# Two relational sweeps of a graph kernel: from two banks in turn to a program with a period of four steps

### What is the reference?

```python
def rgcn_conv(x, W, root, b, src, dst, etype):
    H = jnp.einsum('nd,rde->rne', x, W)
    msg = H[etype, src]
    seg = etype * N_NODES + dst
    deg = jax.ops.segment_sum(jnp.ones((src.shape[0],), x.dtype), seg, num_segments=R * N_NODES)
    norm = jnp.where(deg > 0, 1.0 / jnp.maximum(deg, 1.0), 0.0)
    msg = msg * norm[seg][:, None]
    agg = jax.ops.segment_sum(msg, dst, num_segments=N_NODES)
    return agg + x @ root + b

h = rgcn_conv(x, W1, root1, b1, src, dst, edge_type)
h = jax.nn.relu(h)
out = rgcn_conv(h, W2, root2, b2, src, dst, edge_type)
```

### What does the change do?

The two relational sweeps leave `sweep_pairs` and get a program of their own, `sweep_typed`. Four banks (0, 1, 4, 5) take the turned rows, so that a turn needs the scan of four steps before. ScalarE scales the rows in place, in `GP`, three steps in a row. TensorE's order in the fourth step is look-up, weights, the turns of the next three steps, and only then the turn back; in the other three steps it only turns back. VectorE makes all five groups of comparisons in the fourth step: the last two of this look-up and, around `sort_kinds`, the first three of the next one. Places in the ring of `onehot` run on from one look-up to the next. The types' norms get semaphores of their own. At the start of a sweep ScalarE scales three steps, and only then makes the bf16 pieces of the table.

```diff
-        def sweep_pairs(table, idx_dram, per, scale=False, side={}, look=None, every=0, pieces=None, weights=None):
+        def sweep_pairs(table, idx_dram, per, side={}, look=None, every=0, pieces=None):
...
+        def sweep_typed(table, idx_dram, look, pieces, weights):
+            per, every, full = BODY, 4, 16 * 2 * CPB
+            n_look = per // every
+            is_look = lambda u: u % every == every - 1
+            fetched = [u for u in range(per) if not is_look(u)]
+            slot = lambda u: fetched.index(u % per)
+            banks = (ps[0], ps[1], ps[4], ps[5])
+            ring_slot = lambda u, c: (u // every * CHUNKS + c) % OHR
...
+            def ahead(do, i, u, *rest):
+                do(i + u // per, u % per, *rest)
+            with nc.Block() as block:
+                @block.sync
+                def _(sp):
...
+                    def body(i, u, left):
+                        if u % 2 == 0 and left >= 4 and not (isinstance(i, int) and i == 0 and u < 2):
+                            n = u - 2 if is_look(u - 1) else u - 1
+                            s = gathered[slot(n)]
+                            gated(sp, s, landed(s, i, n, per, full))
+                            j = (u // 2 + 2) % 3
+                            sp.dma_start(idx[:, j, :], idx_dram[i * (per // 2) + u // 2 + 2]).then_inc(idx_in[j], 16)
+                        if u % every == 0 and left >= every - 1:
+                            l = u // every
+                            gated(sp, onehot_up, group(onehot_up, i, l - n_look, 0, CHUNKS))
+                            sp.dma_start(src_rows[l].rearrange("p (h e) -> p h e", h=2),
+                                         src2[i * per + u + every - 1].unsqueeze(0).to_broadcast([NP, 2, BLK])
+                                         ).then_inc(src_in[l], 16)
+                            gated(sp, sorted_up, group(sorted_up, i, l - n_look, 0, 1))
+                            for h in range(2):
+                                sp.dma_start(kinds[l][h * D:(h + 1) * D], norm2[i * per + u + every - 1, h].unsqueeze(0)
+                                             .to_broadcast([D, R4, BLK])).then_inc(kinds_at[l], 16)
+                        gated(sp, scanned, through(scanned, i, u + 1 - FLAGS))
+                        sp.dma_start(hold[:, u % FLAGS, :], hold2[i * per + u].unsqueeze(1).to_broadcast([2, D, BLK])
+                                     ).then_inc(flag_in[u % FLAGS], 16)
+                    all_blocks(sp, body, count=HALF)
...
+                @block.gpsimd
+                def _(g):
+                    def body(i, u, left):
+                        if u % 2 == 0:
+                            s = idx_in[u // 2 % 3]
+                            gated(g, s, landed(s, i, u, 6))
+                        if is_look(u):
+                            return
+                        gated(g, turned_, through(turned_, i, u + 1 - per))
+                        for c in range(CPB):
+                            for h in range(2):
+                                q = (u % 2 * 2 + h) * CPB + c
+                                g.indirect_dma_start(GP[:, slot(u), c, h, :], None, table,
+                                                     bass.IndirectOffsetOnAxis(ap=idx[:, u // 2 % 3, q:q + 1], axis=0)
+                                                     ).then_inc(gathered[slot(u)], 16)
+                    all_blocks(g, body, count=HALF)
+                @block.tensor
+                def _(pe):
+                    def look_up(i, u):
+                        gated(pe, sorted_up, group(sorted_up, i, u // every - 1, 0, 1))
+                        for c in range(CHUNKS):
+                            wait_for(pe, onehot_up, group(onehot_up, i, u // every, c, CHUNKS))
+                            for k in range(CHUNK):
+                                for t in range(3):
+                                    for h in range(2):
+                                        last = pe.matmul(ps[3][h * D:(h + 1) * D, :], pieces[:, c * CHUNK + k, t, :],
+                                                         onehot[:, ring_slot(u, c), k, h * BLK:(h + 1) * BLK],
+                                                         start=c + k + t == 0, stop=c + k + t == CHUNKS + CHUNK)
+                            last.then_inc(looked if c < CHUNKS - 1 else found, 1)
+                    def apply_kinds(i, u):
+                        wait_for(pe, sorted_up, group(sorted_up, i, u // every, 0, 1))
+                        gated(pe, scanned, through(scanned, i, u + 1 - every))
+                        for t in range(R4):
+                            last = pe.matmul(banks[u % 4][:, :], diag[:, t, :], sorted_[:, t, :], start=t == 0, stop=t == R4 - 1)
+                        last.then_inc(turned_, 1)
+                    def turn(i, u):
+                        wait_for(pe, scaled, through(scaled, i, u + 1))
+                        gated(pe, scanned, through(scanned, i, u + 1 - every))
+                        for c in range(CPB):
+                            last = pe.transpose(banks[u % 4][:, c:BLK:CPB], GP[:, slot(u), c].rearrange("p h f -> p (h f)"),
+                                                ident[:, :])
+                        last.then_inc(turned_, 1)
+                    def turn_back(i, u):
+                        wait_for(pe, scanned, through(scanned, i, u + 1))
+                        gated(pe, copied, through(copied, i, u - 1))
+                        for c in range(CPB):
+                            last = pe.transpose(ps[6 + u % 2][:, c * 128:(c + 1) * 128], run[:, u % 2, c:BLK:CPB], ident[:, :])
+                        last.then_inc(backt, 1)
+                    def body(i, u, left):
+                        if is_look(u):
+                            look_up(i, u)
+                            apply_kinds(i, u)
+                            for n in range(1, every):
+                                if left >= n:
+                                    ahead(turn, i, u + n)
+                        turn_back(i, u)
+                    pe.wait_ge(split_act, sent[split_act.num] + 3)
+                    pe.wait_ge(diag_in, sent[diag_in.num] + 32)
+                    for u in range(every - 1):
+                        turn(0, u)
+                    all_blocks(pe, body, count=HALF)
+                @block.vector
+                def _(v):
+                    L = dve_line
+                    L.step(v, v.memset(run[:, :, :], 0.0))
...
+                    def match(i, u, c):
+                        l = u // every
+                        if c == 0:
+                            wait_for(v, src_in[l], landed(src_in[l], i, l, n_look, 16, n_look))
+                            wait_for(v, onehot_up, group(onehot_up, i, l - 1, CHUNKS - 1, CHUNKS))
+                            v.tensor_copy(src_ps, src_rows[l].bitcast(F32)).then_inc(src_up, 1)
+                            wait_for(v, src_up, group(src_up, i, l, 0, 1))
+                        if c == 2:
+                            wait_for(v, found, group(found, i, l - 1, 0, 1))
+                        else:
+                            lo, co = (l - 1, c + 2) if c < 2 else (l, c - OHR)
+                            wait_for(v, looked, group(looked, i, lo, co, CHUNKS - 1))
+                        for k in range(CHUNK):
+                            n = c * CHUNK + k
+                            ins = v.tensor_scalar(onehot[:, ring_slot(u, c), k, :], src_ps.bitcast(I16), node_no[0:NP, n:n + 1],
+                                                  None, ALU.is_equal)
+                        ins.then_inc(onehot_up, 1)
+                    def sort_kinds(i, u):
+                        l = u // every
+                        wait_for(v, found, group(found, i, l, 0, 1))
+                        wait_for(v, kinds_at[l], landed(kinds_at[l], i, l, n_look, 32, n_look))
+                        wait_for(v, turned_, through(turned_, i, u + 1 - every))
+                        for t in range(R4):
+                            ins = v.tensor_tensor(sorted_[:, t, :], ps[3][:, :], kinds[l][:, t, :], ALU.mult)
+                        ins.then_inc(sorted_up, 1)
+                    def scan(i, u):
+                        wait_for(v, turned_, through(turned_, i, u + 1))
+                        s = flag_in[u % FLAGS]
+                        wait_for(v, s, landed(s, i, u, FLAGS))
+                        wait_for(v, scanned, through(scanned, i, u))
+                        wait_for(v, backt, through(backt, i, u - 1))
+                        v.tensor_tensor_scan(run[:, u % 2, :], hold[:, u % FLAGS, :], banks[u % 4][:, :],
+                                             run[:, (u + 1) % 2, BLK - 1:BLK], ALU.mult, ALU.add).then_inc(scanned, 1)
+                    def body(i, u, left):
+                        if is_look(u):
+                            for c in range(OHR, CHUNKS):
+                                match(i, u, c)
```

(113 more changed lines are left out.)

17 lines of the change are left out of this document (2 added, 15 removed).

### Where does the old version spend its time?

The page is one execution under the profiler, slowest core; times in us unless marked ns, Lnnn a source line. Parts: engine busy times, 40 slices in busy tenths (PEclk is TensorE's granted clock), DMA queues, the critical chain, the costliest instruction groups (busy, mean ns, idle before and its releaser), DMA issues. The chain is left out here.

```text
span 6674.8 us, 93840 instructions
## 1 busy us (share of the span) xinstructions
PE 4703.3 (70%) x25732; PEld 2386.7 (36%) x25732; DVE 4144.2 (62%) x5449; ACT 1050.9 (16%) x2570; POOL 4156.6 (62%) x4319
## 2 busy tenths in 40 slices
PE   4686585777775767765767674667777364999996
PEld 2343242444443334333333342222222252333332
DVE  6888875677755666654666662444444686666665
ACT  0000001000012222222222221111111121222221
POOL 5566544777747756536756533777777136777776
PEclk9888786888867888886888885555555585555555
DMA  5454241444425444424544433545454393444443
GB/s 113 112 153 116 80 107 44 86 87 92 84 66 108 104 96 102 94 61 102 107 98 98 96 73 100 127 115 131 127 130 128 81 303 90 111 111 111 110 111 86
DMA packets 813392, 709.50 MB, mean 106 GB/s; under 512 B 327091, under 2 KB 708038, under 8 KB 809036
## 3 DMA queue, kind: packets, MB, share of 16 engines
q1 hardware_dynamic: 370760, 307.07, 17.7%
q0 software_dynamic: 163392, 179.39, 15.7%
q10 hardware_dynamic: 279092, 221.24, 10.2%
HBM read 458.15 MB, written 248.73 MB: 106 GB/s over the span
## 5 line engine op out<-in xcount | busy, mean ns | idle before, releaser
L1010 POOL DMA_INDIRECT G<-tab_d,idx x2368 | 2295.9, 970 | 1342.0 <-issue 767.7
L1102 DVE TENSOR_SCALAR work<-ps,node_no 125x1024 bf16<-125x1024 int16 x2700 | 1816.6, 740 | 791.1 <-PE ps L1029 788.6
L716 POOL DMA_INDIRECT G<-tab_d,idx x1616 | 1544.0, 955 | 520.3 <-issue 488.6
L1029 PE MATMUL ps<-work,PB 125*64 125x512 bf16 x11250 | 1328.0, 400 | 0.0
L1029 PEld LDWEIGHTS ps<-work,PB 125*64 125x64 bf16 x11250 | 649.9, 116 | 666.9 <-issue 142.8
L1163 ACT ACTIVATE O<-ps 128x512 f32<-128x512 f32 x404 | 241.3, 597 | 3020.8 <-PE ps L1065 2958.9
L813 DVE TENSOR_TENSOR work<-ps,work 76x512 f32<-76x512 f32 (+1 forms) x404 | 276.6, 685 | 624.0 <-PE ps L740 583.6
L1133 DVE TENSOR_TENSOR_SCAN run<-hold,run,ps 128x512 f32<-128x512 bf16 x404 | 513.6, 1271 | 234.0 <-PE ps L1039 198.7
L740 PE MATMUL ps<-ident,G 128*76 128x128 f32 (+1 forms) x1616 | 417.0, 413 | 330.8 <-DMA G<-tab_d,idx 256.2
L1065 PE MATMUL ps<-ident,run 128*128 128x128 f32 x1616 | 355.7, 357 | 406.6 <-DVE run L1133 397.5
L1029 PE MATMUL ps<-work,node_tiles 125*64 125x512 bf16 x4950 | 596.7, 407 | 0.0
(11 more groups left out here) (282 smaller groups left out, 3406.5 us busy)
## 6 DMA issues: line engine op xcount, KB each, us to landing
scan_d<-O ACTq DMA_DIRECT2D x505, 256.0 KB
G<-tab_d,idx POOLq DMA_INDIRECT x3984
work<-spread_d SPq DMA_DIRECT2D x404, 152.0 KB
hold<-hold_d SPq DMA_DIRECT2D x404, 128.0 KB
PC<-norm_d SPq DMA_DIRECT2D x68, 512.0 KB
spread_d<-PC ACTq DMA_DIRECT2D x28, 1152.0 KB
msg_d<-G ACTq DMA_DIRECT2D x202, 128.0 KB, 2.3
G<-msg_d SPq DMA_DIRECT2D x101, 256.0 KB, 7.6
```

Of the source, the lines that this page charges most:

```text
L716: g.indirect_dma_start(G[:, u, c, 0:width], None, table, bass.IndirectOffsetOnAxis(ap=idx[:, u // GRP, q:q + 1], axis=0)).then_inc(gathere ...
L1010: g.indirect_dma_start(GP[:, slot(u), c, h, :], None, table, bass.IndirectOffsetOnAxis(ap=idx[:, u // 2 % 3, q:q + 1], axis=0)).then_inc(g ...
L1029: last = pe.matmul(bank[h * D:(h + 1) * D, :], pieces[:, c * CHUNK + k, t, :], onehot[:, c % OHR, k, h * BLK:(h + 1) * BLK], start=c + k + ...
L1102: ins = v.tensor_scalar(onehot[:, c % OHR, k, :], src_ps.bitcast(I16), node_no[0:NP, n:n + 1], None, ALU.is_equal)
```

### How fast was the old version?

| What | Value |
|---|---|
| measured time, median of three | 6679.32 us |
| the profiled execution, its own time | 6676.5 us |
| its span | 6674.8 us |
| busy over the whole span: PE / DVE / ACT / POOL | 70% / 62% / 16% / 62% |
| granted TensorE clock, mean, of full speed | 0.709 |
| from 2400 to 2500 us, in the first relational sweep: PE / DVE / ACT / POOL busy | 70.5 / 69.1 / 22.7 / 59.2 us |
| granted TensorE clock in that stretch | 0.88 |
| five comparisons in line 1102 (one group) | 3.36 to 3.39 us |
| copy of the sources, line 1091 | 0.69 us |
| one scan, line 1133 | 1.27 us |
| four turns back, line 1065 | 0.72 to 1.06 us |
| the eight matmul passes of line 1039 in the first fourth step of the sweep | 5.24 us |
| bf16 pieces of the table, lines 1173 and 1082, from first start to last end | 8.45 us |

### What did the forecast say?

It took a chain passing between TensorE, VectorE and ScalarE as the bound. Shorter periods save 24 x (37.2 - 32.7) = 109 us a sweep, the start costs about 22: net 87, 175 for two, giving 6505 us, range 6440 to 6600.

### Faster or slower?

Faster: a run takes 2.2% less time than it did.

The changed kernel took 6537.02 us, the median of four runs (6525.65 to 6540.61), against 6679.94 us of four runs of the kernel before: a ratio of 0.9784 (95% interval 0.9772 to 0.9796), 143 us less. The forecast was 6505 us with a range from 6440 to 6600.

What follows compares the result with a forecast made beforehand.

Steps and rivals of the forecast that it cites:

- What bounds the kernel: a chain across engines, not a busy one: Relational sweeps: a period of four steps, 37.2 us, is a chain passing between TensorE, VectorE and ScalarE; no engine fills it.
- the three gathered steps wait for scaled rows and for the bank: In each period, three steps wait for ScalarE to scale rows and for the bank: the remaining 13 us.
- GpSimd's 30 us of gathers per period as a floor: Behind the chain, GpSimd issues 24 gathers per period at 1.25 us, 30 us, which the change leaves.
- A period of 32 us by durations, 32.7 us with some of the lower clock: New period from the look-up's start: weights end at 25.2 us, turns and scans about 32; 32.7 with some lower clock.
- 218 had been counted: Saving from shorter periods: 24 x (37.2 - 32.7) = 109 us a sweep, in two sweeps.
- A later start, 22 us per sweep: Sweep start: three gathered steps at 10 us precede the table's pieces, three comparison groups the first scan; about 22 us more.
- Nothing was counted for the end of a sweep: The prediction's sum has terms for the periods and the start of each sweep, none for its end.
- The way to a slower kernel: Longer wait ahead of the weights drops TensorE to low clock: period 38 us, about 6760 us; slower given 0.07.

### Why the prediction came close, and which steps were off

The main cause of the measured gain of 143 us: between the scans of the three gathered steps two chains ran side by side before, ScalarE's copy and scaling ahead of each turn on one side and VectorE's group of comparisons on the other, some 4.5 to 5.5 us a step each, and the change takes both away at once. The period of four steps fell from 37.6 to 33.7 us. Putting the scaling back between the copies, with the comparisons left in their new place, gave a period of 39.2 to 39.8 us and 6800.6 us; the same kernel with only the scaling ahead again, 6380.2 us. Putting two groups of comparisons back between the scans, with the scaling left ahead, gave 38.4 to 38.6 us and 6755.9 us. Either chain alone eats the gain. The part of the period that the chains fill, from the end of the weights to the next look-up, took 13.4 us on average before and 6.9 us after; it took 13.2 us with the scaling back and 12.9 us with the comparisons back.

The steps of the prediction in turn:

- *What bounds the kernel: a chain across engines, not a busy one; the three gathered steps wait for scaled rows and for the bank.* The chain was right, and incomplete: the comparisons between the scans were a second chain of equal weight that the prediction did not name, although its sum used the new order in which they are gone. The bank was overrated: with two banks in place of four the kernel took 6550.6 us, 13.5 us more, as the waits for them added about 0.9 us a period and a faster look-up hid part of that.
- *GpSimd's 30 us of gathers per period as a floor.* It held. The changed kernel stayed above it at 33.7 us; with TensorE turning one step ahead and the look-up started ahead of the last turn back, the period came to 30.6 to 30.8 us, and there GpSimd waited only 7 us in all for index loads and for TensorE.
- *A period of 32 us by durations, 32.7 us with some of the lower clock.* This is the step that was mis-sized. Where the weights ran at the full clock the period was 32.0 us, as summed. But the weights took more than 3.67 us in 37 of the 50 periods, up to 6.75, 5.4 us on average, and the average period was 33.7 us: 1.7 us for the clock, and not 0.7. That is 1.0 us in each of 48 periods. Luck gave some 16 us of it back: the time of a period before was read from a single one, 37.23 us, and was 37.56 us on average. Over two sweeps the periods gave 185 us where 218 had been counted.
- *A later start, 22 us per sweep.* It was there, 16.7 us per sweep in the trace. The third step was scaled 15.8 us later than the first one before, 7.9 us a step and not 10, and the three groups of comparisons were no new cost, as they stood ahead of the first look-up before as well. With the pieces of the table made early again, the first look-up came 16 us earlier and the time fell by 37 us.
- *Nothing was counted for the end of a sweep.* There the slower weights and the new order add 2.3 and 2.9 us.
- *The way to a slower kernel, TensorE at its low clock for weights, turns and much of the look-up, 38 us a period.* It came true for the weights alone, and the longest period was 36.1 us. The twelve passes of the three turns took 1.47 us after slow and after fast weights. The look-up took 17.7 us on average before and after; its start ran in part at the lower clock in both kernels (granted 0.71 over its first 4 us at 2504.19 us before, and 0.60 at 2512.40 us after).

That the slow weights were the clock is shown in two ways. The windows of the changed kernel over the weights of one period and of the next (time; busy us and count of PE, PEld, DVE, ACT and POOL; granted clock; share and GB/s of the DMA):

```profile
2534.18:2540.30 6.12, 6.12 (x8) 2.52 (x9) 3.14 (x5) 0.00 (x0) 4.60 (x6) 0.57 0.16 39
2568.77:2572.44 3.67, 3.67 (x10) 1.71 (x11) 3.15 (x5) 0.00 (x0) 2.75 (x4) 1.00 0.18 46
```

The same eight passes took 6.31 us with 0.57 granted, mostly the level of 1.2 GHz, and 3.67 us with 1.00, the level of 2.4 GHz. And with 28 useless transposes added in TensorE's wait ahead of the weights, all 50 weights took 3.60 to 3.70 us and the kernel 6434.7 us, 102 us less than without them. The Trainium skill, "TensorE: Matmul & The Clock Gate", section "What's actually happening", puts it as "the default state is throttled, and activity releases the throttle"; by that rule the filled wait keeps the full clock, and this run agrees (granted clock 0.96 over 2300 to 2500 us, against 0.89 without the transposes).

The forecast gain was 174 us, and the two profiled spans differ by 136: 33 us less from the periods, 11 us less charged to the start, 5 us more at the ends, and 11 us more in the code outside the sweeps. That code is the same in both, and its cause stays open: it took 4724.9 us before and 4735.8 us after, but only 4725.4 us in the new program with two banks, so the 11 us need not come from the change. The errors partly cancel, so the forecast came closer than its terms.

### What carries over to other kernels?

Where several engines pass a step along, look at each engine's own order between two links of the chain: work of the next stage that stands there, such as a scaling or a group of comparisons, is on the chain even if the engine is idle elsewhere, and two such chains of equal length have to be removed together. After the removal, price TensorE's new wait at the lower clock for what follows it, and check which work is put ahead of the long look-up: it need not wait for the last turn back. What a program does first in a sweep is part of its price: here the table's pieces, made behind three scaled steps and not behind one, cost 37 us. And split a period into parts before calling a change small: with two banks, slower weights and longer waits stood against a faster look-up.

### What did the runs show of the hardware?

The weights after TensorE's wait ran at full rate (3.75 us or less) in all 50 periods where the wait was filled and at most 0.6 us was left of it, in 48 of 50 where it was 2.0 to 2.1 us (the kernel before; the other two are the first of the first sweep and the second of the second), and in 13 of 50 where it was 2.7 to 4.2 us (the changed kernel). Waits of the same 3.84 us were followed by 3.67 us in some periods and by 6.31 us in others, so the length of the wait alone does not tell the time of what follows. With waits of 3.0 to 3.5 us nearly all weights were slow in the kernel where TensorE turns rows one step ahead, and not three steps in a batch (47 of 48), but only 29 of 48 in the one where ScalarE also scales one step ahead. Shorter waits were no safe ones: with two groups of comparisons between the scans the wait was 2.6 to 2.8 us, and 32 of 50 weights were slow.

The look-up shows the same two levels. Its 150 matmuls took 17.7 us on average in the kernel before and in the changed one, and 16.8 us or more in each single case. They took 16.4 us on average where TensorE turns one step ahead and begins the look-up before the last turn back, with a granted clock of 1.00 over the first 4 us at 2529.43 us.
